# Edges kept densely by source chunk, a send stage on 17 tiles a chunk, and padded blocks rebuilt by DRAM-to-DRAM copies in the middle stage

## The diff under test

The sort now scatters the records into a dense table `edges`, in which all edges of a source chunk lie together, block after block, and a chunk takes as many dense sections of 17 x 128 records as it needs (one for up to 2176 edges). The send stage works on these dense sections: 17 tiles instead of 21 columns, with a one-hot over all 126 nodes of the chunk for each edge instead of one over 6 nodes of a block. The middle and the last stage still need the table of blocks (`slots`): for every section SyncE issues 21 copies of 128 records from `edges` into `slots`, DRAM to DRAM, each with a start that it has loaded into a register. Sections 0 and 1 are copied within the send stage, every other one within the middle stage, between the load of drows of one section and the load of slots of the next. The node numbers of the records are now global, so each stage subtracts the base of the chunk first. Some small tiles of the middle stage are shared to make room.

```diff
+DT = 17
+DROWS = P * DT
+MAXD = NC + E // DROWS + 1
+SEND_GROUPS = ((0, 6), (6, 12), (12, DT))
...
@@ sort, gpsimd @@
-                            slots_dram[:, :], bass.IndirectOffsetOnAxis(ap=srow[h][:, t:t + 1], axis=0),
-                            rec[h][:, t, :], None, bounds_check=MAXSEC * SROWS - 1, oob_is_err=False)\
+                            edges_dram[:, :], bass.IndirectOffsetOnAxis(ap=srow[h][:, t:t + 1], axis=0),
+                            rec[h][:, t, :], None, bounds_check=MAXD * DROWS - 1, oob_is_err=False)\
...
@@ new @@
+def pad_blocks(nc, sp, k, s, edges_dram, slots_dram, copied):
+
+    c = sp.value_load(k.walk[0:1, 0, bass.ds(s, 1)], min_val=0, max_val=NC)
+    layer = sp.value_load(k.walk[0:1, 1, bass.ds(s, 1)], min_val=0, max_val=(E // P + 1) * P)
+    _, firsts = nc.values_load_multi_w_load_instructions(
+        k.starts[0:1, bass.ds(c * BPC, BPC)], engines=[sp.engine], min_val=0, max_val=MAXD * DROWS)
+    for b, first in enumerate(firsts):
+        sp.dma_start(slots_dram[bass.ds(s * SROWS, SROWS), :].rearrange("(p b) w -> b p w", b=BPC)[b, :, :],
+                     edges_dram[bass.ds(first + layer, P), :]).then_inc(copied, 16)
...
@@ send, gpsimd @@
-                for g in range(NGR):
+                for g, (t0, t1) in enumerate(SEND_GROUPS):
                     pool.wait_ge(load_set, s * NGR + (g + 1))
                     pool.wait_ge(posd_set, s * NGR + (g + 1))
                     pool.nop(nofuse=True)
-                    for b in range(GB):
+                    for b in range(t1 - t0):
...
@@ send, vector @@
-                link(nc.vector.tensor_tensor(oh[:, :, :], k.iota_j[:, :].unsqueeze(1).to_broadcast([P, BPC, NB]),
-                                             slot[:, :, 0:1].to_broadcast([P, BPC, NB]), ALU.is_equal))
+                for t0, t1 in SEND_GROUPS:
+                    nc.vector.tensor_tensor(
+                        oh[:, t0:t1, :], k.iota_bj[:, :].unsqueeze(1).to_broadcast([P, t1 - t0, CN]),
+                        node[:, t0:t1].unsqueeze(2).to_broadcast([P, t1 - t0, CN]), ALU.is_equal).then_inc(oh_set, 1)
...
@@ middle, sync @@
+            def pad(s):
+                pad_blocks(nc, sp, k, s, edges_dram, slots_dram, copied)
+
+            def padded(s):
+                sp.wait_ge(copied, s * (BPC * 16))
+                sp.nop(nofuse=True)
+
             load_drows(0)
-            with sp.Fori(1, pairs) as s:
+            sp.sem_inc(copied, BPC * 16)
+            next_slots(1)
+            next_drows(1, 1)
+            pad(2)
+            with sp.Fori(2, pairs) as s:
+                padded(s)
                 next_slots(s)
                 next_drows(s, s)
+                pad(s + 1)
             with sp.Fori(0, halves) as i:
                 s = i + pairs
+                padded(s)
                 next_slots(s)
                 next_drows(s, i)
+                pad(s + 1)
```

More of the change, by code:

```diff
@@ L259, in build_sort @@
         ones = sb("ones", [P, 1], F32)
-        empty_s = sb("empty_s", [P, BPC, SREC], F32)
+        EMPTY = EDGE_ROWS // (FILLS * P)
+        empty_s = sb("empty_s", [P, EMPTY, SREC], F32)
+        chunk_tri = sb("chunk_tri", [LO, LO], F32)
+        chunk_cn = sb("chunk_cn", [NC, P], F32)
+        total = sb("total", [LO, HI], F32)
+        upto_h = sb("upto_h", [LO, HI], F32)
+        first = sb("first", [LO, HI], F32)
+        firsts = sb("firsts", [LO, HI], I32)
         empty_d = sb("empty_d", [P, BPC, DREC], F32)
@@ L266, in build_sort @@
         zeros = sb("zeros", [LO, ET], F32)
[L267 to L271, removed]
+        cmax = sb("cmax", [LO, 3], F32)
+        crow = sb("crow", [1, 3, LO], F32)
+        sq = sb("sq", [1, 3, NC], F32)
+        scum = sb("scum", [1, 3, NC], F32)
+        sbase = sb("sbase", [1, 3, NC], F32)
         sbase3 = sb("sbase3", [1, 2, LO], F32)
         zero_row = sb("zero_row", [1, NC], F32)
+        end_row = sb("end_row", [1, BPC], I32)
         basecol = sb("basecol", [LO, 2], F32)
-        cumcol = sb("cumcol", [NC, 2], F32)
-        past = [sb(f"past{k}", [NC, MAXSEC], F32) for k in range(2)]
-        scount = sb("scount", [1, 4], F32)
+        cumcol = sb("cumcol", [NC, 4], F32)
+        dead = [oh_lo[h][:, :, :].rearrange("e t l -> e (t l)").bitcast(F32) for h in range(2)]
+        past = [dead[0][0:NC, 0:MAXSEC], dead[0][0:NC, MAXSEC:2 * MAXSEC], dead[1][0:NC, 0:MAXSEC]]
+        layer = dead[1][0:1, MAXSEC:2 * MAXSEC]
+        scount = sb("scount", [1, 5], F32)
         pg = [sb(f"pg{k}", [LO, GT, HI], F32) for k in range(2)]
@@ L304, in build_sort @@
         rowT_set = sem("rowT_set")
-        rowT_out = [sem(f"rowT_out{a}") for a in range(4)]
+        rowT_out = sem("rowT_out")
         lohi_set = sem("lohi_set")
@@ L350, in _ @@
                 sp.dma_start(rows_dram[a, :].rearrange("(q r x) -> r q x", q=4, x=EP),
-                             rowT[:, a, :].rearrange("r (q x) -> r q x", q=4)).then_inc(rowT_out[a], 16)
-            for a in range(4):
-                sp.wait_ge(rowT_out[a], 16)
+                             rowT[:, a, :].rearrange("r (q x) -> r q x", q=4)).then_inc(rowT_out, 16)
+            sp.wait_ge(rowT_out, 64)
             for h in range(2):
@@ L471, in _ @@
             pe.wait_ge(rowT_set, 4)
-            for k in range(2):
+            for k in range(3):
                 last = nc.tensor.transpose(bank[0][0:1, k * P:k * P + LO], cmax[:, k:k + 1], ident[0:LO, 0:LO])
             last.then_inc(cmax_turned, 1)
+            pe.wait_ge(ident_step, 8)
             pe.wait_ge(sec_set, 1)
[L476 to L480, removed]
-            pe.wait_ge(past_set, 1)
[L482 to L485, removed]
+            nc.tensor.matmul(bank[1][0:LO, 0:1], sbase3[0:1, 0, :], ones[0:1, 0:1], start=True, stop=False)
+            nc.tensor.matmul(bank[1][0:LO, 0:1], chunk_tri[:, :], cmax[:, 2:3], start=False, stop=True)
+            nc.tensor.matmul(bank[1][0:LO, 1:2], sbase3[0:1, 1, :], ones[0:1, 0:1], start=True, stop=True)
+            for k in range(3):
+                nc.tensor.matmul(bank[1][0:NC, 4 + k:5 + k], scum[0:1, k, :], ones[0:1, 0:1], start=True, stop=True)
+            nc.tensor.matmul(bank[1][0:NC, 7:8], sq[0:1, 0, :], ones[0:1, 0:1], start=True, stop=True)\
+                .then_inc(sec_turned, 1)
+            pe.wait_ge(past_set, 1)
+            for k in range(3):
+                nc.tensor.matmul(bank[(2, 3, 6)[k]][0:1, 0:MAXSEC], ones[0:NC, 0:1], past[k][:, :], start=True, stop=True)
+            nc.tensor.matmul(bank[7][0:1, 0:MAXSEC], cumcol[:, 3:4], past[0][:, :], start=True, stop=True)\
+                .then_inc(past_summed, 1)
+            pe.wait_ge(bases_set, 1)
+            nc.tensor.matmul(bank[2][:, 0:MAXSEC], chunk_cn[:, :], past[0][:, :], start=True, stop=True)
+            nc.tensor.matmul(bank[3][:, 0:MAXD], chunk_cn[:, :], past[2][:, 0:MAXD], start=True, stop=True)\
+                .then_inc(past_summed, 1)
             with pe.Fori(0, NG) as g:
@@ L583, in _ @@
                                              AX_X, ALU.max))
-            link, count = links(dve, sec_step)
+            link(nc.vector.tensor_reduce(cmax[:, 2:3], total[:, :], AX_X, ALU.add))
             dve.sem_inc(cmax_set, 1)
             dve.wait_ge(cmax_turned, 1)
[L587 to L591, removed]
@@ L593, in _ @@
+            sqf = sq[:, 0:2, :].rearrange("o k c -> o (k c)")
             link(nc.vector.tensor_scalar(sqf, sqf, float(P - 1), None, ALU.add))
             floor_div(sqf, sqf, P, link)
+            link(nc.vector.tensor_scalar(sq[:, 2, :], sq[:, 2, :], float(DROWS - 1), None, ALU.add))
+            floor_div(sq[:, 2, :], sq[:, 2, :], DROWS, link)
+            sqf = sq[:, :, :].rearrange("o k c -> o (k c)")
             link(nc.vector.tensor_scalar(sqf, sqf, 1.0, None, ALU.max))
[L596 to L601, removed]
+            for k in range(3):
+                last = nc.vector.tensor_tensor_scan(scum[:, k, :], sq[:, k, :], zero_row[:, :], 0.0, ALU.add, ALU.add)
@@ L602, in _ @@
+            link(last)
+            link(nc.vector.tensor_tensor(sbase[:, :, :], scum[:, :, :], sq[:, :, :], ALU.subtract))
+            for at, k, rows in ((0, 2, DROWS), (1, 1, P)):
+                last = nc.vector.tensor_scalar(
+                    sbase3[:, at, :].rearrange("o (c l) -> o c l", l=LPC),
+                    sbase[:, k, :].unsqueeze(2).to_broadcast([1, NC, LPC]), float(rows), None, ALU.mult)
+            link(last)
             dve.sem_inc(sec_set, 1)
+            link(nc.vector.tensor_tensor_scan(upto_h[:, :], total[:, :], zeros[:, 0:HI], 0.0, ALU.add, ALU.add))
@@ L612, in _ @@
             link(nc.vector.tensor_copy(basecol[:, :], bank[1][0:LO, 0:2]))
-            link(nc.vector.tensor_copy(cumcol[:, :], bank[1][0:NC, 4:6]))
-            for k in range(2):
+            link(nc.vector.tensor_scalar(first[:, :], upto_h[:, :], basecol[:, 0:1], None, ALU.add))
+            link(nc.vector.tensor_copy(firsts[:, :], first[:, :]))
+            dve.sem_inc(start_step, 1)
```

(161 more changed lines are left out.)

156 lines of the change are left out of this document (104 added, 52 removed).

## The computation

```python
# x [3125, 32], src, dst [50000], edge_attr_3 [50000, 3]
h = relu(layernorm(x))
x = x + gat_gru(h, src, dst)            # softmax over the edges of each destination, 4 heads
h = relu(layernorm(x))
row, col = src, dst
basis, idx = spline_basis(edge_attr_3)  # 8 of 125 weights an edge
t = elu(spline_conv(ones, row, col, basis, idx, stn1_w, stn1_b))   # 1 -> 64, summed by source
t = elu(spline_conv(t, row, col, basis, idx, stn2_w, stn2_b))      # 64 -> 64
t = elu(t @ stn3_w + stn3_b) @ stn4_w + stn4_b                     # 3 shifts a node
new = clip(edge_attr_3 + t[col] - t[row], 0, 1)
basis2, idx2 = spline_basis(new)
x = x + spline_conv(h, row, col, basis2, idx2, conv_w, conv_b)     # 32 -> 32
```

## Baseline

| | before |
|---|---|
| median time | 3128.52 us (3128.14 to 3130.15, 3 runs) |
| the profiled execution, time / span | 3130.76 us / 3128.8 us |
| PE busy | 1872.7 us (60%) |
| DVE busy | 1752.5 us (56%) |
| POOL busy | 1992.7 us (64%), nearly all in 1967 indirect DMAs |
| ACT busy | 535.4 us (17%) |
| send stage, first to last scatter | 676.6 to 1363.2 us |
| middle stage, first to last load of drows | 1376.3 to 2251.4 us |

### One profiled run, no edit

One profiled execution on the slowest core, in us unless ns is written; L12 is line 12 of the kernel. 1 busy time (PEld: TensorE's weight loads), 2 busy tenths in 40 slices (PEclk: granted clock), 3 DMA queues, 4 the chain that ended last, 5 costly groups with the idle time before them and its releaser, 6 DMA issues. The chain is left out here.

```text
span 3128.8 us, 44495 instructions
## 1 busy us (share of the span) xinstructions
PE 1872.7 (60%) x12429; PEld 1422.4 (45%) x12429; DVE 1752.5 (56%) x5731; ACT 535.4 (17%) x1466; POOL 1992.7 (64%) x2002
## 2 busy tenths in 40 slices
PE   6210000424444444429999999999984566666666
PEld 5210000323444443325566567777753455455555
DVE  6987666433333333346666765666456666666664
ACT  1000000100000000012223223322211222222221
POOL 0277777767777777767665655666201777777774
PEclk9999999999999999999999999999955778777787
DMA  4622222010000000012121111112100111111111
GB/s 145 208 78 78 79 88 68 4 36 15 15 15 15 15 14 14 15 45 47 44 55 43 45 42 43 43 43 55 31 8 9 17 18 18 18 17 17 18 18 15
DMA packets 111352, 125.74 MB, mean 40 GB/s; under 512 B 56587, under 2 KB 86586, under 8 KB 111163
## 3 DMA queue, kind: packets, MB, share of 16 engines
q1 hardware_dynamic: 47796, 87.51, 9.1%
q0 software_dynamic: 62944, 36.28, 7.8%
q10 hardware_dynamic: 548, 1.29, 0.1%
HBM read 99.76 MB, written 27.73 MB: 41 GB/s over the span
## 5 line engine op out<-in xcount | busy, mean ns | idle before, releaser
L1242 POOL DMA_INDIRECT mid_rows<-h1rows,next_index x525 | 530.3, 1010 | 319.1 <-issue 165.8
L1896 POOL DMA_INDIRECT last_rows<-node,next_index x525 | 518.8, 988 | 295.4 <-issue 291.7
L899 POOL DMA_INDIRECT drows<-load,posd x525 | 527.7, 1005 | 168.3 <-issue 159.5
L443 POOL DMA_INDIRECT slots<-rec,srow x392 | 399.3, 1019 | 255.3 <-issue 255.3
L1317 PE MATMUL mid_bank<-mid_sums,w 125*64 125x126 f32 x3200 | 456.8, 470 | 7.4 <-ACT mid_sums L1280 7.4
L1958 PE MATMUL last_bank<-last_mixed,last_bas 128*125 128x192 f32 x1050 | 296.2, 458 | 243.4 <-DVEq L2038 243.4
L959 PE MATMUL send_bank<-oh,bas 128*126 128x6 f32 x1050 | 227.3, 356 | 314.8 <-DVE bas L1035 314.8
L1958 PEld LDWEIGHTS last_bank<-last_mixed,last_bas 128*125 128x125 f32 x1050 | 263.4, 275 | 274.4 <-issue 245.9
L1306 PE MATMUL mid_bank<-mid_mixed,mid_bas 128*125 128x384 f32 x1050 | 353.1, 492 | 53.3 <-DVEq L1411 53.3
L1317 PEld LDWEIGHTS mid_bank<-mid_sums,w 125*64 125x64 f32 x3200 | 320.5, 164 | 137.3 <-ACT mid_sums L1280 15.4
L959 PEld LDWEIGHTS send_bank<-oh,bas 128*126 128x126 f32 x1050 | 225.8, 336 | 332.4 <-issue 331.1
(11 more groups left out here) (303 smaller groups left out, 2265.7 us busy)
## 6 DMA issues: line engine op xcount, KB each, us to landing
blkrow<-key_rows SPq DMA_DIRECT2D x28, 896.0 KB, 8.0
drow<-drows SPq DMA_DIRECT2D x26, 798.0 KB
lorow<-key_rows SPq DMA_DIRECT2D x28, 525.0 KB, 9.7
drows<-empty_d SPq DMA_DIRECT2D x1, 10773.0 KB, 55.9
drows<-load,posd POOLq DMA_INDIRECT x525, 2.2
mid_rows<-h1rows,next_index POOLq DMA_INDIRECT x525, 2.6
last_rows<-node,next_index POOLq DMA_INDIRECT x525, 2.5
slots<-rec,srow POOLq DMA_INDIRECT x392
```

The costliest lines, as they stand in the source:

```text
L443: nc.gpsimd.indirect_dma_start(slots_dram[:, :], bass.IndirectOffsetOnAxis(ap=srow[h][:, t:t + 1], axis=0), rec[h][:, t, :], None, bounds_ ...
L899: nc.gpsimd.indirect_dma_start(drows_dram[:, :], bass.IndirectOffsetOnAxis(ap=posd[g][:, b:b + 1], axis=0), load[g][:, b, :], None, bounds ...
L1242: nc.gpsimd.indirect_dma_start(rows[g][:, b, :], None, h1_dram[:, :], bass.IndirectOffsetOnAxis(ap=t.index[g][:, b:b + 1], axis=0)).then_i ...
L1896: nc.gpsimd.indirect_dma_start(rows[g][:, b, :], None, node3_dram[:, :], bass.IndirectOffsetOnAxis(ap=t.index[g][:, b:b + 1], axis=0)).the ...
```

## Timing with the edit

The kernel now needs 3.1% more time.

The change made the kernel slower: 3226.5 us (3219.21 to 3227.62, 4 runs) against 3129.19 us before in the same comparison, a ratio of 1.031 (95% interval 1.0298 to 1.0322), some 97 us. The forecast was 3150 us.

What follows compares the result with a forecast made beforehand. The prediction took the send stage to be bound by GpSimd's scatters, with the middle stage paying for the gain: 3128.5 - 115 + 137, about 3150 us, range 3040 to 3230 us.

Steps and rivals of the forecast that it cites:

- The send stage and the sort: Send stage and sort: fewer scatters, less what is given back for slower and longer work, leave about -115 us.
- 100 scatters of 1.33 us: Send stage: with 17 tiles a section, 100 of GpSimd's 525 scatters go away, -133 us.
- slower scatters and a longer first section: Send stage: 10 us given back out of the gain from fewer scatters.
- longer work in the sort: Sort: 8 us given back for a longer chain of small VectorE steps and a larger table to clear.
- The one-hots over 126 nodes: Send stage: VectorE's and TensorE's work gets longer, but fits beside 17 scatters of 22 us.
- The first half of the middle stage: Middle stage, first half: drows come earlier in the section than the slots are wanted, so nothing is expected.
- The second half, the step that failed: Middle stage, second half: about 26 us between loads against 13.6 us, some 12.5 us in 11 sections, +137 us.
- The loads of 23 registers: Middle stage, second half, between the loads of drows and slots: SyncE's register loads take 4 us.
- The issues: Middle stage, second half: 21 copies, at least 11.3 us at 0.54 us each, about 16 us with two register addresses.
- The landings of copies and slots: Middle stage, second half: copies and slots take 2 to 3 us each to land, going by a scatter's 2.2 us.
- The way to the other side: Middle stage, second half: copies land within the free 13.6 us, TensorE never waits, about 3014 us; chance of faster 0.37.

## Review

### Why the prediction was right in direction and wrong in size

**The main cause.** The kernel is 97 us slower because SyncE works in order: in the second half of the middle stage it loads registers, checks them, issues 21 copies and waits for them between the load of the destination rows (drows) and the load of the next slots, and ScalarE takes no block sum off TensorE's buffers before those slots are there. TensorE waits 17.4 us in each of 11 sections (191.0 us), a section grows from 35.3 to 55.3 us, and the half from 388.0 to 608.1 us. With the copies moved ahead of that load of drows, and nothing else altered, the half took 388.5 us and the kernel 3007.2 us. The gain of the send stage was there all along.

**The send stage and the sort, right in their sum, with some luck.** The forecast took 100 scatters of 1.33 us away (-133 us), gave 10 us back for slower scatters and a longer first section, and 8 us for longer work in the sort: -115 us. From the start of the program to the middle stage the kernel gained 119.4 us. The terms were less good than the sum. The sort's last scatter comes 2.9 us later; the first scatter of the send stage then comes 4.6 us later still; from the first to the last scatter the stage falls from 686.6 to 566.9 us, 119.7 us less and not 133, in the main because a scatter now takes 1.03 us instead of 1.01 (11 us over 425). A gain of 7.2 us that was not forecast makes up for it: the first load of drows follows the last scatter after 5.9 us instead of 13.1. No run shows why. The one-hots over 126 nodes did not show, since GpSimd still sets the pace: the gap between scatters stays at 0.30 us.

**The first half of the middle stage, right, but with little to spare.** Nothing was expected, since the slots are wanted late in a section there; the half takes 487.8 us instead of 487.2, with the same 21 copies a section. In a section of 33.5 us the copies use up all but 2.1 us of the 15.3 us that were free between the load of the slots and the next load of drows.

**The second half, the step that failed.** The forecast said that about 26 us would stand between the drows and TensorE's next work, against 13.6 us that are free, so 12.5 us a section and +137 us. The mechanism was right; the term that was mis-sized is this cost a section, which measured 20.0 us, +220.1 us in all. In an average section 32.5 us pass from the drows until ScalarE goes on. The parts:

- The loads of 23 registers were put at 4 us. The stretch that holds them takes 9.0 or 11.8 us, 11.0 us on average: 7.0 us more. The load instructions alone were sized well: 0.54 us for two registers, and 4.28 or 1.43 us for the other 21, together 4.0 us on average. What had not been counted at all is the run-time checks of the 21 starts, 5.3 us. With these checks left out the stretch is 3.7 or 6.5 us, and the kernel takes 3169.95 us. The rest, 1.7 us, is the issue of the drows and the arithmetic and checks of the other two registers.
- The issues were put at 16 us, from a pitch of 0.54 us seen with one register address and stretched by guess to two; they take 17.6 us at 0.84 us each, 1.6 us more. The copies of section 2, which the program issues outside its loop with a fixed destination, show what the second register address costs: 14.98 us for 21, 0.71 us each, so 0.13 us.

```profile
1293.80 14.98 SPq L838 DMA_DIRECT2D slots<-edges  x21
```

- With one copy in place of the 21 the kernel takes 3019.9 us. The landings of copies and slots, put at 2 to 3 us each (6 us in the sum), take 1.9 and 2.0 us, 2.1 us less.
- TensorE did not wait from its section's start to ScalarE's: it began 13.4 us after the drows, filled its buffers for 2.4 us, and went on 0.7 us after ScalarE, when a buffer was free again. With the chain of 32.5 us that makes a wait of 17.4 us (32.5 + 0.7 - 13.4 - 2.4), as measured.
- The clock was not counted. After the wait of some 18 us the granted clock is low (0.57 over 4.9 us in one section), and the first block sums run slowly. The second half again, before and after, with the busy time of TensorE's block sums alone (their matmuls, then their weight loads):

```profile
1863.46:2251.43 387.97, 152.62 (x462) 85.34 (x462) 1.00 0.19 44
...
1744.76:2352.82 608.06, 180.01 (x462) 95.46 (x462) 0.84 0.14 30
```

They take 27.4 of the 29.1 us by which TensorE's busy time in this half grew, 2.6 us a section, just what the section lost beyond the 17.4 us of waiting. With one copy in place of the 21, where TensorE waits 0.8 us a section, its busy time falls back to 390.8 us, 2.8 us above that before the change.

Together 17.4 + 2.6 is 20.0 us.

By the Trainium skill ("Runtime: NRT & Kernel Launch", section "Instruction fetch mechanics") a register load from memory takes about 200 ns for each register; for 23 registers an estimate from that page is 4.6 us. The skill tells this of registers loaded from HBM, and here they come from a tile in SBUF. The trace agrees in most sections, with 4.28 us for 21 registers (204 ns each), and not in every fourth, with 1.43 us (68 ns each); the skill says nothing of the checks, which at 5.3 us cost more than the loads. The same skill's "DMA: Bandwidth & Descriptors", section "Anatomy of one DMA", puts the fixed cost of a DMA at about 2.0 us for GpSimd's path. The scatters, which go that way, agree: they land after 2.1 us (2.2 before). The slots are loaded on SyncE's path, for which that figure is not stated; they are used 2.0 us after their issue.

**The way to the other side.** The forecast gave faster, at about 3014 us, a chance of 0.37 for the case that the copies fit into the free time. They did not fit where they stand, and with the order changed the time is within 7 us of that figure.

### What to carry to other kernels

When work is hung onto an engine that only issues transfers, write down that engine's order and ask which load comes behind the new work and who waits for it: here the same copies cost nothing in one half of a stage (with some 2 us to spare), 20 us a section in the other, and nothing again once they stood ahead of a wait that had to be sat out anyway. Price issued work by the whole path on the issuing engine, which is the register loads, their run-time checks, the address arithmetic and the issue itself (31 us for 21 copies of 4 KB here), and not by the bytes. And add what a new wait of TensorE takes from its clock afterwards.

### What was not expected of the hardware

- Checking a loaded register against its bounds is not free: 42 check instructions, two for each of 21 starts, took SyncE 5.3 us, 0.25 us a start. The timeline does not show them, and they look like silence between two issues; the view of the source line has them.
- The load of the same 21 registers took 4.28 us in most sections and 1.43 us in sections 0, 4, 8 and so on to 24, in all four kernels that have it. A chunk's 21 starts take 84 bytes and each section here is one chunk, so every fourth begins at a multiple of 16 bytes of its tile. Whether that is the cause no run shows; rows padded to 24 starts would tell.
- The issue of one copy with register addresses on both sides held SyncE for 0.52 us (against 0.33 to 0.39 us for the loads into SBUF), and the pitch was 0.84 us.
- TensorE's clock fell in a wait of 18 us. In one section of the changed kernel, the stretch in which the first sums run after the wait, and the rest of the section:

```profile
2109.90:2114.80 4.90, 4.29 (x8) 2.47 (x9) 0.00 (x0) 2.56 (x7) 3.03 (x4) 0.57 0.06 13
2115.00:2132.20 17.20, 17.20 (x153) 11.75 (x153) 11.41 (x26) 7.54 (x18) 13.24 (x14) 1.00 0.12 26
```

The clock granted is 0.57 of full speed, close to the lower of its two levels (1.2 of 2.4 GHz), and 1.00 once TensorE has worked again. The Trainium skill tells the same in "TensorE: Matmul & The Clock Gate", section "What's actually happening": the throttled state is the default, and activity releases it.
- In the send stage the granted clock is 0.71 on average, where it was 1.00 before. The rows show no cost, since the gap between GpSimd's scatters stays at 0.30 us. Why the clock is lower is not shown, and a lower clock is not peculiar to the change: of seven more executions of the kernel before, one had a mean clock of 0.81 over its span where the others had 0.92 to 0.93, and at 3124.62 us it was the shortest. No trace of it was kept, so its stage is not known.
